# Two output channels in one pointwise product, and a redone end, in a two-layer binary-convolution kernel

**Profile.** How to read it: one execution, slowest core, us unless ns; L and a number is a source line. 1 busy time by engine, 2 the same in 40 slices (tenths; PEclk the granted TensorE clock), 3 DMA queues, 4 the chain that set the end, 5 groups by cost and what they waited for, 6 DMA issues and landing times.

```text
span 2722.3 us, 44549 instructions
## 1 busy us (share of the span) xinstructions
PE 2618.1 (96%) x13680; PEld 1353.0 (50%) x13680; DVE 2379.4 (87%) x5192; ACT 2219.5 (82%) x3526; POOL 2191.9 (81%) x2188
## 2 busy tenths in 40 slices
PE   3989999999999999999999999999999999999988
PEld 1444555555555555555555555555555555555433
DVE  6998899898999989899898999989899898978764
ACT  5778888888888888887888888888888887888865
POOL 2878888888888888888888888888888888888754
PEclk9999999999999999999999999999999999999999
DMA  8344656656656656656656656656566656544333
GB/s 301 97 132 130 210 192 217 215 187 224 210 187 221 212 189 222 209 195 215 210 191 221 208 196 218 205 196 221 203 203 213 204 198 213 193 160 159 116 116 124
DMA packets 247742, 526.22 MB, mean 193 GB/s; under 512 B 25281, under 2 KB 25281, under 8 KB 247490
## 3 DMA queue, kind: packets, MB, share of 16 engines
q1 hardware_dynamic: 204864, 389.08, 41.0%
q0 software_dynamic: 40960, 134.25, 16.3%
q10 hardware_dynamic: 1682, 0.04, 0.0%
HBM read 389.06 MB, written 135.27 MB: 193 GB/s over the span
## 4 chain that ended last, share of the span: by engine, by line
PE 74%; DVE 8%; POOL 6%; ACT 5%; issue 5%; DMA 1%; ACTq 0%; POOLq 0%; DVEq 0%; SPq 0%
PE dwp L943 16%; PE pwp L955 13%; PE sim L899 12%; PE sim L901 12%; PE sim L900 12%; PE back L923 6%; POOL rows L426 2%; PE misc L885 2%; POOL g_lo L393 2%; ACT g_ring L502 1%; DVE back L750 1%; DVE X L758 1%; DVE bn L656 1%; ACT mid L558 1%; POOL sq_sum L386 1%
## 5 line engine op out<-in xcount | busy, mean ns | idle before, releaser
L899 PE MATMUL sim<-dT_hi,g_hi 128*128 128x512 f16 x2048 | 776.5, 379 | 23.7 <-POOL g_lo L393 18.2
L393 POOL TENSOR_TENSOR g_lo<-g_ring,g_hi 128x512 f16<-128x512 f32 x512 | 594.7, 1162 | 252.6 <-ACT g_hi L510 250.1
L901 PE MATMUL sim<-dT_hi,g_lo 128*128 128x512 f16 x2048 | 776.8, 379 | 0.0
L900 PE MATMUL sim<-dT_lo,g_hi 128*128 128x512 f16 x2048 | 776.7, 379 | 0.0
L515 ACT ACTIVATE sq_ring<-X,aff_q 128x512 f32<-128x512 f32 x512 | 412.8, 807 | 343.2 <-POOL sq_sum L386 343.2
L426 POOL DMA_INDIRECT rows<-table,row_at x512 | 492.5, 962 | 188.2 <-issue 113.1
L943 PE MATMUL dwp<-plane,diag 128*128 128x512 bf16 x2304 | 547.4, 382 | 17.5 <-ACT mid L558 10.2
L724 DVE MAX8 tops<-sim 128x8 f32<-128x512 f32 x512 | 354.6, 693 | 149.3 <-PE sim L901 147.8
L955 PE MATMUL pwp<-mid,pw 128*128 128x512 fp8e4 x2048 | 484.7, 380 | 0.4 <-ACT mid L558 0.4
L502 ACT ACTIVATE g_ring<-X,aff_g 128x512 f32<-128x512 f32 x512 | 412.8, 806 | 78.9 <-POOL g_lo L393 77.2
L522 ACT ACTIVATE g_sel<-X,aff 128x512 f32<-128x512 f32 x512 | 412.0, 805 | 0.0
(11 more groups left out here) (91 smaller groups left out, 3276.9 us busy)
## 6 DMA issues: line engine op xcount, KB each, us to landing
X<-in_x SPq DMA_DIRECT2D x256, 512.0 KB, 5.7
out<-X SPq DMA_DIRECT2D x256, 512.0 KB, 3.8
x_next<-in_x SPq DMA_DIRECT2D x448, 256.0 KB, 4.5
rows<-table,row_at POOLq DMA_INDIRECT x512, 6.1
rows<-in_L_conv_negative_dict SPq DMA_DIRECT2D x1, 1024.0 KB, 5.6
X<-in_L_conv_w_pw SPq DMA_DIRECT2D x1, 1024.0 KB, 8.4
bnv<-in_L_conv_g ACTq DMA_DIRECT2D x2, 2.0 KB, 6.6
bnv<-in_L_conv_b ACTq DMA_DIRECT2D x2, 2.0 KB, 7.1
```

The lines of the kernel that those rows point to most:

```text
L393: pool.tensor_tensor(g_lo[:, g % 2, k], g_ring[:, k % 2], g_hi[:, g % 2, k], ALU.subtract).then_inc(lo_ok, 1)
L899: t_.matmul(sim[t % 2][:], g_h, dT_hi[:, k], start=(k == 0), stop=False)
L900: t_.matmul(sim[t % 2][:], g_h, dT_lo[:, k], start=False, stop=False)
L901: last = t_.matmul(sim[t % 2][:], g_l, dT_hi[:, k], start=False, stop=(k == KC - 1))
```

**Timings so far.**

| what | us |
|---|---|
| measured time, median of 3 (2727.11 to 2730.18) | 2729.14 |
| the profiled execution's own time | 2724.04 |
| its span | 2722.3 |
| TensorE busy | 2618.1 (96%) |
| VectorE busy | 2379.4 (87%) |
| ScalarE busy | 2219.5 (82%) |
| GpSimd busy | 2191.9 (81%) |

**Task.**

```python
def _L0_conv_ref(x, negative_dict):
    f_norm = x / norm(x, axis=1);  d_norm = negative_dict / norm(negative_dict, axis=1)
    sim = einsum('bchw,nc->bnhw', f_norm, d_norm)
    dist = (1.0 - sim) * 0.5
    replace_map = (min(dist, axis=1) < 0.625)
    return x * (1.0 - replace_map) + negative_dict[argmin(dist, axis=1)] * replace_map

def _L1_conv_ref(x, w_dw, w_pw, g1, b1, m1, v1, g2, b2, m2, v2):
    out = depthwise_3x3(sign(x), sign(w_dw))          # 512 channels, padding 1
    out = batchnorm(out, g1, b1, m1, v1)
    out = pointwise_1x1(sign(out), sign(w_pw))        # 512 -> 512 channels
    return batchnorm(out, g2, b2, m2, v2)

x = x + _L0_conv_ref(_gn(x), L0_negative_dict)        # _gn: group norm, 32 groups
x = x + _L1_conv_ref(_gn(x), ...)
```

**Modification.** The signs of two output groups of 128 channels are packed in one fp16 weight: the first plus 1/1024 of the second. One group of 4 products then gives, in one bank, a whole number (the first channel's sum) plus 1/1024 of the second's. The rounding points, by the parity of the first sum, are computed at the start. Per pair of groups:

1. VectorE rounds the bank to the whole number, into `whole` (fp16, in SBUF).
2. TensorE takes `whole` off the bank with one product with minus the identity.
3. VectorE adds the rest, times 1024 and the scale, to X (the second channel).
4. ScalarE writes `whole`, scaled, into the same bank.
5. VectorE adds the bank to X (the first channel).

The taking off of the rounded lower half (line 764 of before, VectorE) becomes one TensorE product with minus a scaled identity. At the end, the last image's pairs come one per step and use four banks (`pwp` and `sim`), the last block's four returns are done in one step over `back` and both `sim` banks, its mean goes through `misc`, and ScalarE makes the masks ahead of the signs. Small setup tiles move into scratch space of other tiles.

```diff
 def unit_step(q, i):
 
-    if q < NI - 1:
-        return STEPS * (q + 1) + 8 + 2 * i
-    return STEPS * NI + 8 + i
+    if q == NI - 1:
+        return TAIL + 6 + i
+    return STEPS * (q + 1) + 8 + 2 * i - (1 if (q, i) == (NI - 2, CS - 1) else 0)
 
 
 def product_step(q, u, m):
 
-    if q < NI - 2 or (q < NI - 1 and u < NU - 1):
-        return STEPS * (q + 1) + 9 + 2 * KC * (u + 1) + m // 2 * 2
-    if q < NI - 1:
-        return STEPS * NI + 8 + m // 4
-    return STEPS * NI + 9 + KC * (u + 1) + m // 2
+    if q == NI - 1:
+        return TAIL + 7 + KC * (u + 1) + m
+    if q == NI - 2 and u == NU - 1:
+        return TAIL + 7 + m
+    if q == NI - 2 and u == NU - 2 and m > 0:
+        return TAIL + 2 + m
+    return STEPS * (q + 1) + 9 + 2 * KC * (u + 1) + 2 * m
+
+
+def pair_bank(n):
+
+    return n % 2 if n < TAIL_PAIRS else (n - TAIL_PAIRS) % 4
 
 
 def bias_step(q, i):
 
     step = unit_step(q, i)
-    return step + (0 if q == NI - 1 else 2 if q == NI - 2 or step % NT == 0 else 3)
+    if q == NI - 1:
+        return step
+    if q == NI - 2:
+        return min(step + 2, TAIL + 5)
+    return step + (2 if step % NT == 0 else 3)
...
+PAIRS = [(q, u, m) for q in range(NI) for u in range(NU) for m in range(KC)]
+PRODUCTS = by_step((product_step(*pair), pair) for pair in PAIRS)
+SPLITS = by_step((product_step(*pair) + 1, pair) for pair in PAIRS)
+SECOND_ADDS = by_step((product_step(*pair) + 2, pair) for pair in PAIRS)
+FIRST_ADDS = by_step((product_step(*pair) + 3, pair) for pair in PAIRS)
...
+def return_step(g, k):
+
+    if g == BLOCKS - 1:
+        return TAIL + NT - 1
+    return NT * (g + 1) + NT - 1 if k == 0 else NT * (g + 2) + k - 1
+
+
+RETURNS = by_step((return_step(g, k), (g, k)) for g in range(BLOCKS) for k in range(KC))
+SUMS = {(TAIL + NT - 1 if q == NI - 1 else STEPS * (q + 1) + MEAN_AT - 1): q for q in range(NI)}
+MEANS = {(TAIL + NT if q == NI - 1 else STEPS * (q + 1) + MEAN_AT): q for q in range(NI)}
...
-        pw = sb("pw", [P, KC, C], FP8)
+        pw = sb("pw", [P, KC, 2, P], FP16)
...
+        minus16 = sb("minus16", [P, P], FP16)
+        minus_units = sb("minus_units", [P, P], FP16)
...
+        def back_bank(g, k):
+
+            return sim[k - 1] if g == BLOCKS - 1 and k in (1, 2) else back
+
+        def pair_sums(n):
+
+            return (pwp + sim)[pair_bank(n)]
...
+            pool.tensor_scalar(minus16[:], ident[:], -1.0, None, ALU.mult).then_inc(pool_setup, 1)
+            pool.tensor_scalar(minus_units[:], ident[:], -1.0 / UNIT, None, ALU.mult).then_inc(pool_setup, 1)
...
-                at_least(act, pw_ok, 2 * KC * (q * NU + u - 1))
+                at_least(act, pw_ok, KC * (q * NU + u - 1))
...
+            def place_whole(q, u, m):
+
+                n, k = q * CS + KC * u + m, 2 * (m % 2)
+                act.wait_ge(second_ok, n + 1)
+                a.activation(pair_sums(n)[:], whole[:, m % 2], ACT.Copy,
+                             scale=bn_i[:, 1, k:k + 1]).then_inc(placed_ok, 1)
...
+                if step >= TAIL + NT:
+                    for q, i in UNITS.get(step - 2, []):
+                        mids(q, i, 1)
+                        mids(q, i, 0)
...
-                for q, i in UNITS.get(step - 2, []):
-                    mids(q, i, 1)
-                    mids(q, i, 0)
-                if returned(step + 1):
-                    g_again(*returned(step + 1))
+                if step < TAIL + NT:
+                    for q, i in UNITS.get(step - 2, []):
+                        mids(q, i, 1)
+                        mids(q, i, 0)
+                for gb, k in RETURNS.get(step + 1, []):
+                    g_again(gb, k)
...
+                for q, u, m in SECOND_ADDS.get(step, []):
+                    place_whole(q, u, m)
...
+            v.tensor_scalar(bn_packed[:], bn_i[:, 1, :], PACK, None, ALU.mult)
+            v.scalar_tensor_tensor(pw[:].rearrange("p k j c -> p (k j) c"), sign_pairs[:, :, 1], 1.0 / PACK,
+                                   sign_pairs[:, :, 0], ALU.mult, ALU.add)
+            v.tensor_tensor(sign_products, sign_pairs[:, :, 1], sign_pairs[:, :, 0],
+                            ALU.mult).then_inc(overlap_in, 1)
...
+            def rounding_points():
+
+                dve.wait_ge(overlap_mm, 1)
+                then(v.tensor_scalar(overlap, pwp[0][:, 0:2], 0.5, None, ALU.mult))
+                then(v.tensor_scalar(nearest, overlap, ROUND, ROUND, ALU.add, ALU.subtract))
+                then(v.tensor_tensor(odd_half, overlap, nearest, ALU.subtract))
+                then(v.scalar_tensor_tensor(odd, odd_half, 4.0, odd_half, ALU.mult, ALU.mult))
+                v.tensor_scalar(round_at[:], odd, ROUND, None, ALU.add).then_inc(weights_ok, 1)
...
-            def take_lower_off(q, i):
-
-                dve.wait_ge(lower_ok, q * CS + i + 1)
-                v.scalar_tensor_tensor(dwp[i % 2][:], lower[:, i % 2], -1.0 / UNIT, dwp[i % 2][:], ALU.mult,
-                                       ALU.add).then_inc(upper_ok, 1)
-
-            def finish(q, u, m):
-
-                n = m % KC
-                dve.wait_ge(pw_ok, 2 * CS * q + 2 * KC * u + m + 1)
-                dve.wait_ge(bias_ok, q * CS + KC * u + n + 1)
-                xv = X[:, q % 2, n, px(u + m // KC * NU)]
-                v.scalar_tensor_tensor(xv, pwp[m % 2][:], bn_i[:, 1, n:n + 1], xv, ALU.mult,
-                                       ALU.add).then_inc(out_ok, 1)
+            def split_pair(q, u, m):
+
+                n, j = q * CS + KC * u + m, m % 2
+                dve.wait_ge(pw_ok, n + 1)
+                at_least(dve, placed_ok, n - 1)
+                v.tensor_scalar(whole[:, j], pair_sums(n)[:], round_at[:, j:j + 1], round_at[:, j:j + 1], ALU.add,
+                                ALU.subtract).then_inc(whole_ok, 1)
+
+            def add_first(q, u, m):
+
+                n, k = q * CS + KC * u + m, 2 * (m % 2)
+                dve.wait_ge(placed_ok, n + 1)
+                dve.wait_ge(bias_ok, q * CS + KC * u + k + 1)
+                xv = X[:, q % 2, k, px(u + m // 2 * NU)]
+                v.scalar_tensor_tensor(xv, pair_sums(n)[:], 1.0, xv, ALU.mult,
+                                       ALU.add).then_inc(first_ok, 1)
+
+            def add_second(q, u, m):
+
+                n, k = q * CS + KC * u + m, 2 * (m % 2) + 1
+                dve.wait_ge(rest_ok, n + 1)
+                dve.wait_ge(bias_ok, q * CS + KC * u + k + 1)
+                xv = X[:, q % 2, k, px(u + m // 2 * NU)]
+                v.scalar_tensor_tensor(xv, pair_sums(n)[:], bn_packed[:, k:k + 1], xv, ALU.mult,
+                                       ALU.add).then_inc(second_ok, 1)
...
-                for q, u, m in PRODUCTS.get(step - 1, []):
-                    finish(q, u, m)
+                for q, u, m in FIRST_ADDS.get(step, []):
+                    add_first(q, u, m)
+                for q, u, m in SPLITS.get(step, []):
+                    split_pair(q, u, m)
+                for q, u, m in SECOND_ADDS.get(step, []):
+                    add_second(q, u, m)
...
+                early = RETURNS.get(step, [])[:1]
+                for gb, k in early:
+                    keep(gb, k)
...
-                if returned(step):
-                    residual(*returned(step))
-                for q, i in UNITS.get(step - 1, []):
-                    take_lower_off(q, i)
+                if step == TAIL - 1:
+                    choose(g)
+                for gb, k in early:
+                    residual(gb, k)
+                for gb, k in RETURNS.get(step, [])[1:]:
...
-                at_least(pe, x1_ok, KC * g + k)
+                if g == BLOCKS - 1 and k:
+                    pe.wait_ge(top_used, NT * BLOCKS)
+                    pe.wait_ge(x1_ok, KC * g + (1 if k == KC - 1 else 0))
+                else:
+                    at_least(pe, x1_ok, KC * g + k)
...
+            def take_lower_off(q, i):
+                pe.wait_ge(lower_ok, q * CS + i + 1)
+                t_.matmul(dwp[i % 2][:], minus_units[:], lower[:, i % 2], start=False, stop=True,
+                          skip_group_check=True).then_inc(upper_ok, 1)
...
             def pointwise(q, u, m):
 
-                n = m % KC
+                n, j = q * CS + KC * u + m, m % 2
                 if m == 0:
                     pe.wait_ge(mid_ok, 2 * (q * CS + KC * (u + 1)))
-                pe.wait_ge(out_ok, 2 * CS * q + 2 * KC * u + m + 1)
+                if n < TAIL_PAIRS + 4:
+                    at_least(pe, first_ok, min(n - 1, TAIL_PAIRS))
+                else:
+                    pe.wait_ge(first_ok, n - 3)
+                if n == TAIL_PAIRS + 2:
+                    pe.wait_ge(x1_ok, KC * BLOCKS)
                 for k in range(KC):
-                    last = t_.matmul(pwp[m % 2][:], pw[:, k, n * P:(n + 1) * P],
-                                     mid[:, u % 2, k, m // KC], start=(k == 0), stop=(k == KC - 1))
```

(143 more changed lines are left out.)

31 lines of the change are left out of this document (9 added, 22 removed).

**Effect.** Run time went up by 2.7%.

The changed kernel takes 2799.84 us (median of 5 runs, 2796.62 to 2800.41), the kernel before in the same comparison 2727.11 us. The ratio is 1.0267, 95% interval 1.0255 to 1.028: slower by 73 us, where 2648 us was forecast. The profiled execution of the changed kernel has a span of 2798.2 us.

The account below looks back on a forecast made before the run. The prediction took TensorE to set the pace where the change acts. Its terms, 2729 - 69 (steady part) - 12 (end) + 3 (setup), gave 2651 us; it forecast 2648 us, range 2612 to 2695 us.

Parts of the forecast that it names:

- TensorE sets the pace before: Between 320 and 2400 us TensorE is busy for 2070.55 of 2080 us, VectorE 1886.76, ScalarE 1751.76.
- Net 32 products fewer, 6.9 us per image, 104 us: TensorE, per image: 64 products removed, 32 added, about 0.216 us each; 104 us over the fifteen images overlapping the next.
- VectorE has 15 us of slack in an image, ScalarE 25, so 2 to 3 us go to waits: Per image of about 160 us: of the 6.9 us saved, 2 to 3 are lost to waits, 35 us in all.
- ScalarE gets 16 copies of 0.6 to 0.7 us, 10 us per image: Copies into PSUM add 10 us per image to ScalarE, sized by its 579 ns copy; ScalarE would be 95% full.
- VectorE stays level, the rounding being of the size of what it replaces: On VectorE, 16 operations of line 764 (691 ns) become 16 roundings of the same size; the 32 sums stay 32.
- The strongest way to the other side: VectorE and ScalarE wait for each other; 240 overlapped pairs cost 0.5 us each, no end gain: 2745 us; slower 0.07.
- 12 us off at the end: At the end, halved last products, half-images no longer stopping the chain, and a last block over several banks save 12 us.
- The setup adds 3 us: At the start, the setup adds about 3 us to the time.

**Why the prediction was wrong.**

The main cause first. The change puts a ScalarE copy behind a square that is held until GpSimd has added another square, and GpSimd adds it behind four gathers. That wait closes a loop of ScalarE and GpSimd, once per block of 512 pixels: the sum lets the held square go, ScalarE works on in its order to the next high part, GpSimd makes the low part from it, packs, issues the gathers and adds again. With the copy off it the loop took 20.15 us in the block that was followed, where a block took 20.4 us before the change, with TensorE busy nearly throughout. The copy lengthened it past that, and VectorE, which waits for the copy, passed the delay on: TensorE waited 92 us for VectorE in the steady stretch of 2080 us, once per block. With GpSimd's sum put ahead of the gathers and nothing else touched, the changed kernel fell from 2799.8 to 2680.6 us; with the copy alone put ahead of the square it took 2723.4 us. The time of one image in the steady part, the period, was 163.07 us before the change and 167.79 after it.

1. **"TensorE sets the pace before": right in the main.** It was busy for 2070.55 of 2080 us. With the lower half taken off by TensorE in the kernel before, sixteen more products per image, the kernel was slower by 34 us. But with GpSimd's sum put ahead of the gathers there it was faster by 17 us, so TensorE was not alone. The image was put at "about 160 us" where it takes 163.07; the slack of the other engines comes out the same.

2. **"Net 32 products fewer, 6.9 us per image, 104 us": not paid out.** The products went: instructions of TensorE fell from 13680 to 13176, its busy time from 2618 to 2553 us. But the price held only while TensorE was the limit, and the next limit lay less than 1 us per image below. With the copy ahead of the square the period was 162.58 us, against 163.07 before the change; eight rounds of the loop of 20.15 us are 161 us.

3. **"VectorE has 15 us of slack in an image, ScalarE 25, so 2 to 3 us go to waits": this step failed.** Waits took 11.6 us per image, the 6.9 us of the products and 4.7 more. The slack was read from busy shares. ScalarE's idle time was no reserve: of 503 us over the run, 343 were one wait for GpSimd inside that loop, and work put behind the wait lengthens the loop. TensorE stood idle for 120 us of 2080, where it stood idle for 9. The Trainium skill (Perfetto Trace Analysis, "Identifying the Most-Contended Engine") says to take the engine with the highest occupancy for the bottleneck and to optimize it first. Here the measurement differs: of the changed kernel's engines TensorE was the busiest, at 91%, but had 14% of its chain of waits, while GpSimd, the least busy at 78%, led that chain with 29%; moving one operation in GpSimd's order, with no work taken away, gave 119 us. ScalarE, at 85%, was no limit either: 94 us less of its work, with the copy already ahead of the square, gave 7 us.

4. **"ScalarE gets 16 copies of 0.6 to 0.7 us, 10 us per image": size right, place missed.** They took 675 ns. What counted was the order: about 166 us of copies are in both kernels, the changed one and the one with the copy ahead of the square, and the times differ by 76 us. That is 5.2 us per image, 0.65 us per block, the size of one copy of the two in each block. Of the 5.2 us, 3.9 stayed when VectorE no longer waited for the copy, and 1.3 came by way of that wait. The Trainium skill (PSUM — Partial Sum Buffer, "Engine vs sequencer instructions") calls ScalarE's queue strictly first in, first out. The trace agrees: a copy whose input was ready at 1511.1 us ran at 1515.15, after a square that had kept ScalarE idle for 2.81 us.

5. **"VectorE stays level, the rounding being of the size of what it replaces": roughly.** The rounding took 802 ns, not 691, the two sums 735 and 684 ns against 740: 50 ns more per pair, 0.8 us per image. The busy time fell from 2379 to 2364 us, but it is no measure of this: the same instructions were busy for 2420 us with the copy ahead of the square and for 2464 with GpSimd's sum early. VectorE's 233 us of idle time ahead of the first sum were mostly a consequence: moving that sum later removed the wait and brought back 19 us.

6. **The strongest way to the other side, 0.5 us lost per pair, 2745 us: right in kind, too small and not the right loop.** Its 2745 us is 2729 - 104 + 120, so the 0.5 us is the whole loss of a pair, not one "beyond what the products give back"; measured so, a pair lost 11.6 / 16 = 0.73 us. It had VectorE and ScalarE waiting for each other. The exchange between them is not too long by itself: with only GpSimd's order changed the pairs ran in 160.11 us per image.

7. **"12 us off at the end": wrong.** From the last maximum over `sim` to the end it took 120.4 us, where it took 116.9 before. The return of the last block did get shorter, from 27.5 to 22.8 us up to the last mean. Units go at 4.16 us instead of 4.27. But after the last unit the pairs are no longer limited by TensorE: each needs rounding, second sum, copy and first sum in turn, 2.83 us per pair. From the last mask's end to the last sum's end that is 18.2 us (2776.4 to 2794.6), against 8.4 before (2710.3 to 2718.7). The granted clock was 0.66 of full speed over the last 20 us, a mix of its two levels (1.2 and 2.4 GHz); TensorE was busy for 16.3 of the 20 us before and for 6.9 of these, but no product stands in this chain. The chain of waits of the changed kernel there (start us, us, what):

```profile
2785.37 0.70 ACT pwp L622
...
2786.70 0.80 DVE whole L848
2787.51 0.67 DVE X L866
...
2788.20 0.70 ACT pwp L622
```

8. **"The setup adds 3 us": right**, 3.8 us up to the first mean.

The terms add up to 2651 us, as the prediction says; its forecast of 2648 is 3 us less, without a reason given.

What stays open: the changed kernel with GpSimd's sum early keeps 20.0 us per block, where TensorE's products alone would ask for about 19.5 by the saving of 6.9 us per image. TensorE stands idle there for 51.8 us of the steady 2080, 4.0 us per image or 0.5 us per block, and 41.7 us of it are its wait for VectorE's rounding. The sizes agree; what the time would be without that wait was not tested.

**What to carry to other kernels.**

Before new work is placed on an engine with slack, ask what its idle time is made of. An idle stretch that ends with another engine's release may belong to a loop that is just under the bottleneck, and work put behind such a wait in a fixed order can cost its full length (here 0.65 us per block for a copy of 0.67 us), while the same work ahead of the wait costs little (here 94 us of it taken away again gave back 7). And before the saving on the limiting engine is counted, follow the loops that pass it by: the gain ends at the longest of them.

**What the runs showed that was not expected.**

- The place of one operation was worth 119 us (2799.8 to 2680.6 us) in a kernel where no engine was over 91% busy; the same move in the kernel before was worth 17 us.
- The largest wait that the change brought (233 us of VectorE for the copy) was worth 19 us when VectorE's waiting sum was moved later, and 76 us when the copy was moved ahead of the square: 2781.1 and 2723.4 us.
- Taking 11 us of VectorE's work per image off a kernel in which TensorE was busy for 99.5% of the time, at the price of 3.5 us on TensorE, cost 2.0 us and not 3.5. TensorE's idle time in the steady stretch went from 9.45 us to nothing, 0.7 us per image. Matmul records overlap, 379 ns long at a spacing of 216, so a gap of up to 163 ns between two does not show as idle. By the starts of the products, the time beyond their usual spacing fell from about 17 to 2 us in the stretch, 1.2 us per image: most of the 1.5 us between 3.5 and 2.0.
